# A vision tower with routed experts: the first tile's up-projection, unread products ahead of it, and the memory order of the experts' results

## The diff under test

Three edits. TensorE issues 14 unread 128x128 products once the experts of the tiles are known and 8 more once all rows are scattered, and then turns tile 0. The first group of four tiles is taken out of the loop, and in it the turn of tile 1 stands behind the up-projection of tile 0. The results' rows in `expert_parts` are numbered by partition and chunk: 32 rows of one partition lie side by side, and within a chunk first the tiles' first results and then their second ones; so a chunk comes back in one transfer in which each of 98 partitions reads one contiguous piece. Chunks are of 5, 5, 4 and 2 tiles instead of four of 4.

```diff
-BACK = 4
+BACK = (0, 5, 10, 14, TILES)
...
-    token = np.arange(TILES) * P + r[:, None]
-    small[:, C_TOKEN:C_REGION] = np.stack([token, token + TOKENS], -1).reshape(P, 2 * TILES)
+    first_of_tile = np.array([2 * lo + t - lo for lo, hi in zip(BACK, BACK[1:]) for t in range(lo, hi)])
+    second_of_tile = np.array([lo + hi + t - lo for lo, hi in zip(BACK, BACK[1:]) for t in range(lo, hi)])
+    part = np.stack([first_of_tile, second_of_tile], -1).reshape(2 * TILES)
+    small[:, C_TOKEN:C_REGION] = part + 2 * TILES * r[:, None]
...
+        back = ring_flat[0:P, 0:2 * TILES * D].rearrange("p (r d) -> p r d", r=2 * TILES)
+        PARTS = list(zip(BACK, BACK[1:]))
...
-            for c in range(BACK):
-                for k in range(2):
-                    r0 = k * TOKENS + c * TB * P
-                    sp.dma_start(back[k][:, c * TB:(c + 1) * TB, :],
-                                 parts[r0:r0 + TB * P, :].rearrange("(t p) d -> p t d", p=P)).then_inc(s_slot[c], 16)
+            parts_of = parts[0:2 * TOKENS, :].rearrange("(p r) d -> p r d", p=P)
+            for c, (lo, hi) in enumerate(PARTS):
+                sp.dma_start(back[:, 2 * lo:2 * hi, :], parts_of[:, 2 * lo:2 * hi, :]).then_inc(s_slot[c], 16)
...
+            def warm(n):
+                for _ in range(n):
+                    pe.matmul(PS[0][:, 0:128], ident[:, :], ident[:, :], start=True, stop=True, skip_group_check=True)
-            def four(i, last):
+            def four(i, last, first=False):
                 for b in (0, 2):
                     hidden(b, 4 * i + b + 1)
+                    if first and b == 0:
+                        turn(1, 16)
                     hidden(b + 1, 4 * i + b + 2)
...
+            pe.wait_ge(s_route, EXPERTS_KNOWN)
+            warm(14)
+            pe.wait_ge(s_scat, 16 * 2 * TILES + 16)
+            warm(8)
             turn(0, 16)
-            turn(1, 16)
-            with pe.Fori(0, QUAD - 1) as i:
+            four(0, False, first=True)
+            with pe.Fori(1, QUAD - 1) as i:
                 four(i, False)
...
-                act.dma_start(out_rows[:, c * TB:(c + 1) * TB, :], h_all[:, c * TB:(c + 1) * TB, :]).then_inc(s_out, 16)
+                act.dma_start(out_rows[:, lo:hi, :], h_all[:, lo:hi, :]).then_inc(s_out, 16)
...
-                y0, y1 = (back[k][:, c * TB:(c + 1) * TB, :] for k in range(2))
-                h = h_all[:, c * TB:(c + 1) * TB, :]
-                dve.wait_ge(s_slot[c], 32 * (E // SLOTS) + 32)
+                y0, y1 = back[:, 2 * lo:lo + hi, :], back[:, lo + hi:2 * hi, :]
+                h = h_all[:, lo:hi, :]
+                dve.wait_ge(s_slot[c], 32 * (E // SLOTS) + 16)
```

More of the change, by code:

```diff
@@ L246, in vit_tower @@
         token = sb("token", [ET, YE, 1], U32)
-        back = [ring_flat[0:P, TILES * D * k:TILES * D * (k + 1)].rearrange("p (t d) -> p t d", t=TILES) for k in range(2)]
+        back = ring_flat[0:P, 0:2 * TILES * D].rearrange("p (r d) -> p r d", r=2 * TILES)
+        PARTS = list(zip(BACK, BACK[1:]))
         h_all = sb("h_all", [P, TILES, D])
@@ L303, in vit_tower @@
         QUAD = ETILES // 4
-        TB = TILES // BACK
         def slot_of(e):
@@ L438, in moe_scalar @@
             out_rows = out.rearrange("(t p) d -> p t d", p=P)
-            for c in range(BACK):
+            for c, (lo, hi) in enumerate(PARTS):
                 act.wait_ge(s_route, BIASED + 2 * c + 2)
-                act.dma_start(out_rows[:, c * TB:(c + 1) * TB, :], h_all[:, c * TB:(c + 1) * TB, :]).then_inc(s_out, 16)
-            act.wait_ge(s_out, 16 * BACK)
+                act.dma_start(out_rows[:, lo:hi, :], h_all[:, lo:hi, :]).then_inc(s_out, 16)
+            act.wait_ge(s_out, 16 * len(PARTS))
         def moe_gpsimd(pool):
```

## The computation

```python
def _L1_ffn_ref(x, Wr, W1, b1, W2, b2):          # x: layernorm of h, width 192; D_FF = 768
    probs = jax.nn.softmax(jnp.einsum('bld,ed->ble', x, Wr), axis=-1)
    top_p, top_idx = jax.lax.top_k(probs, 2)
    gating = jnp.sum(jax.nn.one_hot(top_idx, 16) * top_p[..., None], axis=-2)
    gate_e = jnp.moveaxis(gating, -1, 0)
    def step(y, params):
        W1e, b1e, W2e, b2e, ge = params
        h = gelu(jnp.einsum('bld,df->blf', x, W1e) + b1e, approximate=False)
        out = jnp.einsum('blf,fd->bld', h, W2e) + b2e
        return (y + ge[..., None] * out, None)
    y, _ = jax.lax.scan(step, jnp.zeros_like(x), (W1, b1, W2, b2, gate_e))
    return x + y
# last line of the tower:  h = h + _L1_ffn_ref(_layernorm(h), ...)
```

## Baseline

| what | value |
|---|---|
| time, median of 3 runs | 714.9 us (712.1 to 716.52) |
| time of the profiled execution, and its span | 713.67 us, 712.0 us |
| busy: PE, DVE, ACT, POOL | 88%, 60%, 47%, 42% of the span |
| PE busy in slices 30 to 38 of 40 (each 17.8 us) | 9 tenths or more in each |
| PE busy in slice 40 | 0 tenths |
| chain that ended last | PE 66%, DVE 13%, issue 7%, POOL 6%, DMA 5% |

### Its profile

How to read it: one execution, slowest core, us unless ns; L and a number is a source line. 1 busy time by engine, 2 the same in 40 slices (tenths; PEclk the granted TensorE clock), 3 DMA queues, 4 the chain that set the end, 5 groups by cost and what they waited for, 6 DMA issues and landing times.

```text
span 712.0 us, 19191 instructions
## 1 busy us (share of the span) xinstructions
PE 629.9 (88%) x6848; PEld 498.5 (70%) x6848; DVE 428.0 (60%) x1530; ACT 332.0 (47%) x653; POOL 297.2 (42%) x398
## 2 busy tenths in 40 slices
PE   7698999999999999999999897893599999999970
PEld 6557568578568568568568456672599999999970
DVE  3867588588588588588588495546244444444424
ACT  1054534435435345344345253222277777777740
POOL 2521641761762661671671562374133333333220
PEclk9999999999999999999999998997699999999995
DMA  8520010000000001001000389000355355421107
GB/s 308 150 76 19 2 23 16 17 17 17 17 4 30 17 0 34 17 0 34 17 0 0 88 234 319 10 11 27 100 179 173 115 178 177 141 81 42 36 23 203
DMA packets 28706, 52.53 MB, mean 74 GB/s; under 512 B 4427, under 2 KB 19631, under 8 KB 28290
## 3 DMA queue, kind: packets, MB, share of 16 engines
q1 hardware_dynamic: 21272, 40.00, 18.2%
q0 software_dynamic: 5408, 10.35, 4.6%
q10 hardware_dynamic: 1994, 1.76, 0.8%
HBM read 37.97 MB, written 14.13 MB: 73 GB/s over the span
## 4 chain that ended last, share of the span: by engine, by line
PE 66%; DVE 13%; issue 7%; POOL 6%; DMA 5%; SPq 1%; ACT 1%; POOLq 0%; DVEq 0%
PE slot L388 11%; PE slot L372 8%; PE slot L762 7%; PE slot L693 6%; PE slot L377 5%; PE slot L831 5%; PE slot L767 4%; PE slot L718 3%; PE slot L700 3%; PE slot L686 3%; PE slot L875 3%; POOL expert_rows L1466 3%; PE slot L823 2%; DMA b<-in_w_last 2%; PE slot L863 2%
## 5 line engine op out<-in xcount | busy, mean ns | idle before, releaser
L1388 POOL TENSOR_SCALAR mv<-mv 98x2 f32<-98x2 f32 x32 | 7.6, 236 | 204.3 <-DVE mv L1624 204.3
L465 POOL DMA_INDIRECT expert_parts<-ye,token x40 | 39.8, 996 | 121.1 <-DVE ye L553 114.1
L762 PE MATMUL slot<-ring,xnT 128*113 128x384 f32 x192 | 73.0, 502 | 3.5 <-DVE ring L1600 1.9
L533 DVE COPY pT<-ring 128x1152 f32 x40 | 32.3, 807 | 63.8 <-PE slot L377 60.5
L372 PE MATMUL slot<-xeT,pT 128*128 128x128 f32 x480 | 63.4, 283 | 0.0
L372 PEld LDWEIGHTS slot<-xeT,pT 128*128 128x128 f32 x480 | 58.9, 195 | 2.4
L1171 ACT ACTIVATE xnT<-slot 96x196 f32<-96x196 f32 (+1 forms) x64 | 19.1, 329 | 73.1 <-PE slot L686 37.0
L762 PEld LDWEIGHTS slot<-ring,xnT 128*113 128x113 f32 x192 | 31.0, 179 | 25.1 <-issue 5.7
L767 PE MATMUL slot<-ring,xnT 64*113 64x384 f32 x192 | 44.5, 538 | 0.0
L388 PE MATMUL slot<-pr 128*128 128x192 f32 x240 | 42.4, 327 | 0.0
L388 PE MATMUL slot<-qT,pr 128*128 128x192 f32 x240 | 42.3, 326 | 0.0
(11 more groups left out here) (210 smaller groups left out, 1545.5 us busy)
## 6 DMA issues: line engine op xcount, KB each, us to landing
ring<-in_w SPq DMA_DIRECT2D x16, 579.0 KB
ring<-in_w SPq DMA_DIRECT2D x16, 576.0 KB
expert_rows<-blank SPq DMA_DIRECT2D x16, 394.1 KB
x_in<-in_x SPq DMA_DIRECT2D x16, 294.0 KB, 2.9
xe<-expert_rows POOLq DMA_DIRECT2D x40, 97.0 KB, 3.2
ring<-expert_parts SPq DMA_DIRECT2D x8, 294.0 KB
ring<-in_w_moh SPq DMA_DIRECT2D x1, 1742.0 KB, 10.9
b<-in_b SPq DMA_DIRECT2D x1, 1536.0 KB, 6.2
```

Source lines behind the costliest of these rows:

```text
L465: pool.indirect_dma_start(out=parts, out_offset=bass.IndirectOffsetOnAxis(ap=token[:, b, 0:1], axis=0), in_=ye[:, b, :], in_offset=None).t ...
L533: dve.tensor_copy(w1[n].unsqueeze(1), ring[:, bass.ds(slot_of(e), 1), 0:W1C]).then_inc(s_w1, 1)
L762: pe.matmul(PS[hf][0:G, b * BANK:b * BANK + n], xnT[1][:, hf, 128 * b:128 * b + G], w_moh[:, c0:c0 + n], start=True, stop=False, skip_grou ...
```

## A guess before measuring

TensorE was taken as the limit between the two ends, and VectorE's additions as the limit at the end. The start's 2.4 us and the end's 3.0 or 3.5 were put together as 5.5 us: 709.4 us, range 706.2 to 712.8.

## On the chip

New time over old: 0.993, so faster.

The changed kernel takes 709.1 us (median of 20 runs, 704.86 to 713.5) against 714.15 us for the kernel before (20 runs, 710.88 to 718.14). The ratio is 0.993, with a 95% interval of 0.9912 to 0.9948: 5.0 us less, between 3.7 and 6.3. The profiled execution has a span of 706.4 us.

What follows compares the result with a forecast made beforehand.

Steps and rivals of the forecast that it cites:

- whatever starts the tiles earlier ends them earlier by as much: Between the two ends TensorE is busy nine tenths or more of every slice, so an earlier start is kept in full.
- The start: Start of the expert tiles: earlier up-projection of tile 0 and higher TensorE clock, taken as 2.4 us saved.
- the clock: Unread products raise TensorE's clock from 0.50 before tile 0 starts: another 1.2 us, unless it falls again while rows are in flight.
- The upper sum: Gain at the start of the tiles if the clock is up when tile 0 starts: 2.9 us.
- the earlier up-projection of tile 0: With the turn of tile 1 moved, tile 0's up-projection starts near 504.7 instead of 507.19, some 2.5 us sooner.
- the gap that the moved turn of tile 1 opens: Turn of tile 1 and its copy open a gap ahead of the second up-projection, costing about 0.8 us.
- The lower sum: Gain at the start of the tiles without any gain from the clock: 1.7 us.
- The end: Way back of results: additions done 2.4 us sooner, last store 0.6 us less; 3.0 us, or 3.5 if the first chunk lands early.
- the loads' rate: Loads of the results: long contiguous pieces at 350 GB/s or so, 2.41 MB in 6.9 us instead of 10.7.
- the first landing: Arrival of the first chunk of results, letting additions begin: taken as 4.3 us after the first load's issue.
- The weights' rows as a model of rate: For the loads of the results, the 350 GB/s or so was taken from the 4.6 KB weight rows.
- The slower time: Load of the results: 98 long pieces spread badly over 16 DMA engines, adding 10.7 us: 723 us; slower by over 1%, chance 0.04.

## Afterwards

### Why the prediction of 709.4 us held, and which of its terms were off

**The main cause.** The gain of 5.0 us (709.1 against 714.15 us, ratio 0.993, 0.9912 to 0.9948) has two parts. The larger is the start of the expert tiles: from the instruction that makes the tiles' experts known to the first down-projection it takes 15.9 instead of 18.9 us, 3.0 us less, and only the unread products and the moved turn together do it. The smaller is the way back of the results, 1.9 us between one trace of each kernel, 1.1 us between the means of five and four traces of either way back. Timed alone, the start's edits gave a ratio of 0.9922 (0.9897 to 0.9948) and the way back's 0.9956 (0.9928 to 0.9983), so both take part.

**That whatever starts the tiles earlier ends them earlier by as much was right.** From the first down-projection to the last product's end, eleven traces, of the two kernels and of variants of them with other starts and ends, all have 176.53 or 176.54 us.

**The start, forecast at 2.4 us (between 1.7 without the clock and 2.9 with it): 3.0 measured. The upper sum was right in its terms, the lower one was not.** The forecast had 2.5 us for the earlier up-projection of tile 0, 1.2 us for the clock, and took off 0.8 us for the gap that the moved turn of tile 1 opens. Between the traces of the two kernels the up-projection starts 2.83 us sooner after the experts are known (9.51 against 12.34 us). At a granted clock of 1.00 instead of 0.50 its first twelve products took 1.58 instead of 2.77 us, and the next piece of TensorE's work came 1.25 us sooner behind its start (2.38 against 3.63 us). The turn of tile 1 and the wait for its copy then cost 1.11 us: 2.83 + 1.25 - 1.11 is 2.97 us.

The lower sum, 1.7 us from the moved turn without the clock, did not show. With the turn moved and no products, the stretch from the known experts to the first down-projection took 20.1 us in one trace and 18.7 in another, against 18.9 and 18.7 with TensorE's old order. In the better one the first up-projection did start 2.3 us sooner, but the clock stayed at 0.50 through all of it (4.4 instead of 3.6 us; with the old order it rose before its end), and the turn of tile 1 with the wait behind it took 1.4 us: 0.2 us are left. In the other trace most of the second up-projection ran at 0.50 too. With the products and the turn in its old place the stretch took 19.1 and 18.8 us: the clock stood at 1.00 until the rows of tile 1 landed, and fell to 0.50 within a microsecond of the work's start, after 3.5 and 3.0 us of idling. So the two edits have no worth of 1.7 and 1.2 us one by one. The products bring the clock up, and the moved turn gives TensorE work before it falls again; either alone gave between minus 1.2 and plus 0.2 us in its two traces. The timed ratios of either alone, 0.9992 (0.9953 to 1.003) and 0.9986 (0.995 to 1.0022), do not speak against this, but are too wide to show it.

The Trainium skill, TensorE: Matmul & The Clock Gate, "Part 1: The HAM clock gate", states that the throttled state is the default and that activity releases it; by that rule the changed kernel's trace agrees, with 0.50 while TensorE stood still and 1.00 after the unread products.

**The end, forecast at 3.0 us: the loads' rate and the first landing were mis-sized.** The forecast let 2.41 MB come at 350 GB/s, as the weights' rows did, with the first addition 4.3 us after the first load's issue, for which it gave no working. In the changed kernel it began at 5.19 us, and at 4.9 to 5.6 in the four other traces of this way back, against 4.4 to 4.9 in four traces of the old one: the first chunk comes later, not sooner. Its size alone does not explain that, since with four equal chunks, the first as large as before, the first addition still began at 5.0 us; the cause is open. The rate was short as well: from the loads' first packet to their last the 2.41 MB took 9.1 us in the changed kernel, 266 GB/s, and 8.7 to 9.3 us in the five traces of this way back, where 6.9 was forecast; the old way took 9.2 to 11.1 us in four, the kernel before 11.1. Nor is the length of the pieces worth what was forecast. Loaded three times each, in turn, within one execution, the eight transfers of 768-byte pieces took 11.4 us on average and the four of long pieces 11.0, while one form swung by up to 1.3 us. What the new way back does give is that the additions run with hardly a wait: 7.7 to 7.9 us from first to last in five traces, near the 7.7 that was forecast, where the old way took 8.2 to 9.8 in four. And the last store is shorter, by 0.2 to 0.4 us. From the first issue to the end that makes 15.4 to 15.8 us and once 16.3, against 15.8 to 17.7: 1.1 us by the means (15.75 and 16.83, of few traces that nearly touch), and 1.9 between one trace of each kernel, since that trace of before had slow loads (9.61 us of additions with their waits).

The weights' rows as a model of rate also left out how a transfer of 98 rows is spread. The four loads left 56 packets beside the 392 of data, 14 for each load. The Trainium skill, DMA: Bandwidth & Descriptors, "Why a DMA increments its semaphore by 16 and not by 1", states that a transfer takes the largest number of engines up to 16 that divides the slowest dimension of both its sides, and that each of these engines writes the semaphore once: 14 for 98 rows, 16 for 96 and 2 for 2. The trace agrees, with 4 x 14 such packets, and with 4 x (16 + 2) where each load was split into 96 and 2 partitions. But the spread does not explain the rate: as 96 and 2 partitions the same bytes took 12.4 us against 11.0, slower in each of three turns. Why is open; that form also has twice as many transfers.

**The slower time, 723 us if the long pieces spread badly, did not come.** The loads of 98 pieces had 14 such packets each, but so had the eight loads of the kernel before (3,248 = 8 x (392 + 14) packets), and the new loads were not slower than those.

**Why the total held.** In part by luck: the start gave 0.6 us more than forecast, the end 1 to 2 us less, and the two errors partly cancel. (The forecast's 2.4 and 3.0 make 5.4 us, not 5.5, and were taken off a first median of 714.9 us; against 714.15 us the gain is 5.0.) The sum by stretches, 3.0 and 1.1 to 1.9 us, is 4.1 to 4.9, inside the timed 3.7 to 6.3. One number stays unexplained: with the start's edits alone the timed gain was 5.6 us (3.7 to 7.4), where the trace shows 3.1; with the way back's alone it was 3.1 us (1.2 to 5.1).

### What to carry to other kernels

Two edits that act through the clock are not to be priced one by one: ask for each whether TensorE has work at the moment when the clock is up, and what idle gap the edit itself opens. Price a load by a load of its own shape, in the same execution if the difference matters, and look at when its first piece lands: here the work behind the load began 5.19 us after the issue instead of 4.91, though the load as a whole was faster. Where the part ahead of a change wanders by more than the change gives, read stretches from a fixed instruction instead of whole times.

### What the hardware showed that was not expected

- The stretch between the last round's start (a conversion at 399.7 to 403.3 us) and the instruction that makes the experts known took 90.4 to 96.5 us in eleven traces, though no edited instruction runs there. This alone spreads whole times by 6 us. It goes with TensorE's clock: the granted clock of this stretch was 0.90 to 0.91 in the three shortest (90.4 to 91.1 us) and 0.85 to 0.89 in the eight others, 0.85 and 0.86 in the two longest (96.5 and 96.0 us). What sets it is open. The four traces with the old way back have 93.4 to 96.5 us, the seven with the new row order 90.4 to 94.6; no run tells whether that is chance, so this stretch may have a part in whole-time differences that the others do not explain.
- Work alone does not always raise the clock at once: without the products TensorE was busy from 500.30 to 505.41 and the clock stayed at 0.50, while in the kernel before it rose some 3 us after the work began at 506.71 (0.50 from 509 to 510, 0.97 from 510 to 511).
- 2.41 MB in long pieces came slower as eight transfers of 96 and 2 partitions (12.4 us, 4 x (16 + 2) semaphore packets) than as four of 98 (11.0 us, 4 x 14), in the same execution.
- The same form of load, on the same memory, swung by 0.6 to 1.3 us between turns of one execution, with no additions or stores beside it.
